# Query projection of the second attention inside the feed-forward chunks, W2's low parts loaded per tile, weights split tile by tile, sums inverted in attention

## What was changed

- The fourth stage goes. Its products, 12 for each of 32 tiles, run in `feed_forward`: the four tiles of a chunk during the next chunk, after the tiles in QUERY_AT, those of the last chunk behind the end. The finished x1 is split by ScalarE and GpSimd, and the rotation is done by VectorE from the product's bank.
- The turned cosines and sines are stored by the first project and loaded per chunk.
- Of W2's low parts four tiles are in SBUF; they are stored to DRAM in the first chunk and loaded per tile in the others.
- The weights are split piece by piece between the tiles of the first chunk (high on ScalarE, low on VectorE).
- The sums of the first three batches are inverted in the first attention, those of the last early in the feed-forward.
- In the causal attention VALUES_AFTER is (7, 7) in place of (4, 7), MOST and CALM are 1 and 200 in place of 2 and 100, and both diagonals of a pair are cleared ahead of the pair's sum.
- The loops over chunks in the feed-forward are unrolled.

```diff
 def project(nc, tag, sources, jobs, rope=None, turned=None):
...
+                        if turned is not None and g % NTILE == KT:
+                            sp.wait_ge(trig_ready, b * NCH + hf + 1)
+                            sp.dma_start(turned[bass.ds(b * NCH + hf, 1), :, :].rearrange("c p n -> p (c n)"),
+                                         trig[:, 0, :, :].rearrange("p a n -> p (a n)")).then_inc(trig_stored, 16)
...
+def attend(nc, tag, q, k, v, att, sums, mask=None, scan=None, inverse=None):
+    VALUES_AFTER = (7, 7) if causal else (4, 7)
+    MOST, CALM = (1, 200) if causal else (2, 100)
...
+                if inverse is not None and b >= 0 and quad == 1:
+                    for x in range(2):
+                        sp.wait_ge(sum_stored[x], 16 * QUADS * (b + 1))
+                    if b:
+                        sp.wait_ge(inverse_stored, 16 * b)
+                    sp.dma_start(packed[:, :], packed_lines(sums, b)).then_inc(packed_loaded, 16)
+                if inverse is not None and b >= 0 and quad == 2:
+                    sp.wait_ge(packed_ready, b + 1)
+                    sp.dma_start(packed_lines(inverse, b), packed[:, :]).then_inc(inverse_stored, 16)
...
-                if g + 2 < N:
-                    clear(g + 2)
+                for x in (g + 2, g + 3):
+                    if x < N:
+                        clear(x)
                 w, w2 = steps[g % NP][3], steps[(g + 1) % NP][3]
                 pool.wait_ge(used, g + 2)
                 to = probs[:, g % PROBS, :, w - w2:w]
                 nc.gpsimd.tensor_tensor(to, to, probs[:, (g + 1) % PROBS, :, 0:w2], ALU.add).then_inc(added, 1)
-                if g + 3 < N:
-                    clear(g + 3)
...
+def feed_forward(nc, tag, att, sums, inverse, x, w, out, w2_low, turned, q_out):
+    AHEAD = 3
+    LOWS = 4
+    SUMMED = (2, 9)
+    TOTALLED, MEAN, CENTRED, SQUARED, VAR, SCALED, SHIFTED = 1, 2, 2, 3, 4, 5, 6
+    HIGH_AT = (11, 15)
+    QUERY_AT = (3, 5, 9, 10)
+    TURN_AT = (4, 6, 10, 11)
+    PAIR_AT, PAIR_HIGH_AT, PAIR_LOW_AT, PAIR_STORED_AT = (6, 12), (7, 13), (8, 15), (9, 15)
...
+            def load_low(g):                                                   # SyncE
+                if g >= NCHUNK * FT:
+                    return
+                n, f = divmod(g - LOWS, FT)
+                sp.wait_ge(g_used[f % 2], outputs(n, f))
+                f = g % FT
+                sp.dma_start(w2_lo[:, f % LOWS, :].bitcast(FP32), w2_low[f, :, :]).then_inc(low_loaded[f % LOWS], 16)
...
+            for n in range(NCHUNK):                                            # SyncE
+                for f in range(FT):
+                    if n == 0 and f + AHEAD < SPLITS:
+                        if f + AHEAD + 2 < SPLITS:
+                            load_weights(f + AHEAD + 2)
+                        if f % 2 == 0 and f + AHEAD < 2 * WP:
+                            store_low((f + AHEAD) // 2)
+                    if n or f >= FT - AHEAD:
+                        load_low(n * FT + f + AHEAD)
+                    if f == 0 and n:
+                        store_x(n - 1)
+                    if f == SUMMED[0] + 1:
+                        load_piece(n + 1, 1)
+                    if n and f in PAIR_STORED_AT:
+                        store_queries(n - 1, PAIR_STORED_AT.index(f))
+                    if f == FT - AHEAD:
+                        load_piece(n + 2, 0)
+                        load_trig(n)
...
+            def turn(n, t):                                                    # VectorE
+                pair, x = divmod(t, 2)
+                places = pair_places(n, pair)
+                dve.wait_ge(q_ready, n * KT + t + 1)
+                for part, to in enumerate(places):
+                    nc.vector.scalar_tensor_tensor(to[:, x, :], query_bank(n, t), bq[:, t:t + 1], trig[:, part, :],
+                                                   ALU.add, ALU.mult).then_inc(q_turned, 1)
...
             def output(n, f):                                                  # TensorE
-                pe.wait_ge(w_ready, 2 * (f // WF) + 2)
+                if n == 0:
+                    pe.wait_ge(w_ready, 2 * (f // WF) + 2)
+                else:
+                    pe.wait_ge(low_loaded[f % LOWS], 16 * ((n - 1) * (FT // LOWS) + f // LOWS + 1))
                 pe.wait_ge(g_ready[f % 2], n * (FT // 2) + f // 2 + 1)
...
+            def query_tile(n, t):
+                pe.wait_ge(x_split, (n + 1) * KT)
+                if n or t:
+                    pe.wait_ge(q_turned, 2 * (n * KT + t))
+                c = slice(t * P, (t + 1) * P)
+                product(query_bank(n, t), [(wq_hi[:, k, c], wq_lo[:, k, c]) for k in range(KT)],
+                        [(y_hi[:, n % 2, k, :], y_lo[:, n % 2, k, :]) for k in range(KT)], True, True).then_inc(q_ready, 1)
...
+            for n in range(NCHUNK):
+                hidden(n, 0)
+                for f in range(FT):
...
+                    if f + 1 < FT:
+                        hidden(n, f + 1)
+                    output(n, f)
+                    if n and f in QUERY_AT:
+                        query_tile(n - 1, QUERY_AT.index(f))
+            last_queries(NCHUNK - 1)
...
-    project(nc, "q1", [(x1, None)], [("r", 0, a["Wq1"], a["bq1"], (q1h, q1l))], rope)
```

More of the change, by code:

```diff
@@ L474, in attend @@
     SCANS = 8
+    INVERTED = [(b + 1) * QUADS + 2 for b in range(B - 1)]
     SCAN = B * KB // SCANS
@@ L566, in deal @@
                 if pair >= 0 and x in VALUES_AFTER:
-                    now += CHANGE + spread(steps[(2 * pair + VALUES_AFTER.index(x)) % NP][3])
+                    now += CHANGE + sum(spread(steps[(2 * pair + y) % NP][3]) for y in range(2) if VALUES_AFTER[y] == x)
             if pair >= 1:
@@ L583, in attend @@
         sum_sb = m.sb("sum_sb", [P, 2, CH])
+        packed = m.sb("packed", [P, P])
         ones = m.sb("ones", [P, DH])
@@ L971, in program @@
                             scores(u, masked)
-                        if x in VALUES_AFTER:
-                            values(2 * pair + VALUES_AFTER.index(x))
+                        for y in range(2):
+                            if VALUES_AFTER[y] == x:
+                                values(2 * pair + y)
                     if pair:
@@ L1056, in feed_forward, with of_chunk @@
         x_ready = m.sem("x_ready")
-        stored = m.sems("stored", KT)
+        x_hi_ready = m.sem("x_hi_ready")
+        x_split = m.sem("x_split")
+        x_stored = m.sems("x_stored", KT)
+        trig_loaded = m.sem("trig_loaded")
+        q_ready = m.sem("q_ready")
+        q_turned = m.sem("q_turned")
+        q_summed = m.sem("q_summed")
+        q_hi_ready = m.sem("q_hi_ready")
+        q_lo_ready = m.sem("q_lo_ready")
+        q_stored = m.sems("q_stored", 2)
         block = m.block()
-        DVE_STEPS = SPREAD + 2 + KT
+        def of_chunk(n):
+            b, hf = divmod(n, NCH)
+            return slice(b * D, (b + 1) * D), slice(hf * CH, (hf + 1) * CH)
@@ L1061, in raw_piece, with split_places @@
         def raw_piece(k):
             half = w_raw[:, k % 2 * KT // 2:(k % 2 + 1) * KT // 2, :].rearrange("p a n -> p (a n)")
-            return half.rearrange("p (k n) -> p k n", k=KT if k % 2 == 0 else WF)
-        def at(slot, step):
-            return [p for p in range(PIECES) if START[p] + step == slot]
+            return half.rearrange("p (k n) -> p k n", k=KT if k < 2 * WP and k % 2 == 0 else WF)
+        def split_places(k):
+            c = k // 2
+            if k >= 2 * WP:
+                part = slice((k - 2 * WP) * WF, (k - 2 * WP + 1) * WF)
+                return wq_hi[:, part, :], wq_lo[:, part, :]
+            if k % 2 == 0:
+                part = slice(c * WF * P, (c + 1) * WF * P)
+                return w1_hi[:, :, part], w1_lo[:, :, part]
+            return w2_hi[:, c * WF:(c + 1) * WF, :], w2_lo[:, c % 2 * WF:(c % 2 + 1) * WF, :]
@@ new lines, in pair_places, with query_bank, outputs @@
+        def pair_places(n, pair):
+            if n == NCHUNK - 1 and pair == 1:
+                spare = aux[:, :, :, :].rearrange("p a k n -> p (a k n)").rearrange("p (a n) -> p a n", n=CH)
+                return spare[:, 0:2, :], spare[:, 2:4, :]
+            return cosed[:, :, :], sined[:, :, :]
+        def query_bank(n, t):
+            if n == NCHUNK - 1:
+                return (hid[:, 0, :], hid[:, 1, :], stat[:, :], q_bank[:, :])[t]
+            return q_bank[:, :]
+        def outputs(n, f):
+            return n * (FT // 2) + f // 2 + 1
@@ L1070, in _, with load_x @@
         @block.sync
         def _(sp):
-            def load_x(b, c):
-                sp.dma_start(xin[:, :, :], x[bass.ds(b * D, D), c].rearrange("(k p) n -> p k n", p=P)).then_inc(x_loaded, 16)
-            def load_inverse(b, c, p):
+            def load_x(r, p):
+                rows, cols = of_chunk(r)
+                c = slice(cols.start + p * PT, cols.start + (p + 1) * PT)
```

(259 more changed lines are left out.)

275 lines of the change are left out of this document (125 added, 150 removed).

## What the kernel has to compute

```python
# layer 0: 16 heads of 32
Q, K, V = q @ Wq.T + bq, k @ Wk.T + bk, k @ Wv.T + bv
scores = where(causal, einsum('bhqd,bhkd->bhqk', Q_, K_) / D_HEAD ** 0.5, -1e9)
att = einsum('bhqk,bhkd->bhqd', softmax(scores), V_)
att_h = layer_norm(att + q, ln_g, ln_b)
x1 = gelu(att_h @ W1.T + b1) @ W2.T + b2 + att_h          # 512 -> 2048 -> 512
# layer 1, query = x1, key = value = ctx
q = apply_rope(x1 @ q_w + q_b, query_pos); k = apply_rope(ctx @ k_w, key_pos)
attn = softmax(where(attn_mask, -inf, einsum('bhnc,bhmc->bhnm', q, k) * SCALE))
out = einsum('bhnm,bhmd->bhnd', attn, ctx @ v_w + v_b) @ proj_w + proj_b + x1
```

## Baseline

| | us |
|---|---|
| median of 3 runs | 3317.46 (3316.67 to 3324.09) |
| the profiled execution's own time | 3321.69 |
| its span in the profile | 3320.1 |
| TensorE busy | 2944.4 (89% of the span) |
| VectorE busy | 1960.4 (59%) |
| GpSimd busy | 1470.8 (44%) |
| ScalarE busy | 1289.1 (39%) |

### One profiled run, no edit

How to read it: one execution, slowest core, us unless ns; L and a number is a source line. 1 busy time by engine, 2 the same in 40 slices (tenths; PEclk the granted TensorE clock), 3 DMA queues, 4 the chain that set the end, 5 groups by cost and what they waited for, 6 DMA issues and landing times. The chain is left out here.

```text
span 3320.1 us, 42862 instructions
## 1 busy us (share of the span) xinstructions
PE 2944.4 (89%) x15496; PEld 1900.2 (57%) x15496; DVE 1960.4 (59%) x3048; ACT 1289.1 (39%) x2321; POOL 1470.8 (44%) x668
## 2 busy tenths in 40 slices
PE   4999997999999935999999995629999999999947
PEld 3888874444445414888788884524444444444436
DVE  6565655666666535545445454757777777777533
ACT  1222212555555521222222221214666666666611
POOL 4232312656655520011100014446876877866655
PEclk8999995999999967999999998868999999999979
DMA  5565655444444223111111113555242424242059
GB/s 201 192 206 192 207 169 134 115 116 115 109 103 106 65 89 102 51 51 51 33 38 51 51 51 107 173 163 124 63 91 68 99 55 112 55 99 55 17 177 300
DMA packets 237131, 361.86 MB, mean 109 GB/s; under 512 B 19761, under 2 KB 127794, under 8 KB 236978
## 3 DMA queue, kind: packets, MB, share of 16 engines
q1 hardware_dynamic: 207346, 273.76, 30.1%
q0 software_dynamic: 19904, 68.73, 6.7%
q10 hardware_dynamic: 9728, 17.31, 1.5%
HBM read 240.71 MB, written 118.49 MB: 108 GB/s over the span
## 5 line engine op out<-in xcount | busy, mean ns | idle before, releaser
L810 ACT ACTIVATE att_probs<-att_t_bank 128x512 f32<-128x512 f32 (+3 forms) x1792 | 866.0, 555 | 629.0 <-PE att_t_bank L913 623.4
L763 POOL TENSOR_TENSOR att_probs<-att_probs 128x2048 f32<-128x2048 f32 (+1 forms) x224 | 884.8, 3950 | 492.4 <-PE att_acc L931 490.4
L841 DVE TENSOR_REDUCE att_row_max<-att_s_bank 128x1 f32<-128x512 f32 (+3 forms) x1024 | 637.8, 634 | 332.1 <-PE att_s_bank L892 253.1
L892 PE MATMUL att_s_bank<-att_ks,att_qs 96*128 96x512 f32 (+3 forms) x1792 | 727.9, 428 | 64.9 <-DMA att_ks<-scratch_k1l 42.9
L913 PE MATMUL att_t_bank<-att_qs,att_ks 97*128 97x512 f32 (+3 forms) x1792 | 675.6, 398 | 13.6 <-DMA att_qs<-att_neg_max 10.6
L892 PEld LDWEIGHTS att_s_bank<-att_ks,att_qs 96*128 96x128 f32 x1792 | 344.6, 197 | 485.2 <-DVE att_unit_max L841 155.8
L841 DVE TENSOR_REDUCE att_unit_max<-att_s_bank 128x1 f32<-128x512 f32 (+3 forms) x768 | 473.8, 617 | 171.2 <-PE att_s_bank L872 127.7
L931 PE MATMUL att_acc<-att_probs,att_vs 128*32 128x512 f32 (+3 forms) x3584 | 439.2, 563 | 22.5 <-POOL att_probs L750 22.4
L913 PEld LDWEIGHTS att_t_bank<-att_qs,att_ks 97*128 97x128 f32 x1792 | 339.7, 195 | 84.2 <-ACT att_probs L810 37.7
L1143 POOL TENSOR_TENSOR ffn_y_lo<-ffn_h,ffn_y_hi 128x1024 fp32r<-128x1024 f32 x18 | 43.5, 2418 | 685.0 <-ACT ffn_y_hi L1173 685.0
L1190 ACT ACTIVATE ffn_gelu<-ffn_hid,ffn_b 128x512 f32<-128x512 f32 x128 | 88.3, 690 | 530.4 <-PE ffn_hid L1310 530.3
(11 more groups left out here) (139 smaller groups left out, 4044.1 us busy)
## 6 DMA issues: line engine op xcount, KB each, us to landing
scratch_v<-proj_full SPq DMA_DIRECT2D x64, 256.0 KB
att_qs<-scratch_q0h SPq DMA_DIRECT2D x64, 256.0 KB, 6.9
att_ks<-scratch_k0h SPq DMA_DIRECT2D x32, 512.0 KB, 10.1
att_vs<-scratch_v SPq DMA_DIRECT2D x32, 512.0 KB, 4.9
scratch_att<-att_att_sb ACTq DMA_DIRECT2D x64, 256.0 KB, 3.5
att_qs<-scratch_q1h SPq DMA_DIRECT2D x64, 256.0 KB, 7.5
att_ks<-scratch_k1h SPq DMA_DIRECT2D x32, 512.0 KB, 9.7
q_raw<-scratch_x POOLq DMA_DIRECT2D x10, 1024.0 KB, 9.5
```

The lines of the kernel that those rows point to most:

```text
L763: nc.gpsimd.tensor_tensor(to, to, probs[:, (g + 1) % PROBS, :, 0:w2], ALU.add).then_inc(added, 1)
L810: nc.scalar.activation(probs[:, g % PROBS, h, 0:w], t_bank[:, u % TBANKS, 0:w], ACT.Exp, scale=SCALE).then_inc(exps, 1)
L841: nc.vector.tensor_reduce(to[:, half % 2, h * HT + t:h * HT + t + 1], s_bank[:, i % SBANKS, 0:w], AX.X, ALU.max).then_inc(s_free, 1)
L892: last = nc.tensor.matmul(to[:, 0:w], qs[0:ROWS, n % RING, hf, h, t * P:(t + 1) * P], ks[0:ROWS, n % RING, h, k0:k0 + w], start=True, stop ...
```

## Measured

The edit saved 3.6% of the run time.

The changed kernel takes 3199.8 us (median of four, 3193.0 to 3213.7) against 3319.9 us before: ratio 0.9643, 95% interval 0.9608 to 0.9678, that is 120 us faster. The time lies in the forecast range, 30 us above the forecast of 3170.

The account below looks back on a forecast made before the run. The prediction took TensorE to bound the kernel, with the loss lying between stages. It summed 3317 - 92 (queries) - 40 (feed-forward start) - 15 (first attention) = 3170 us, range 3125 to 3220.

Parts of the forecast that it names:

- the query projection: Between feed-forward and second attention: 336 of the stage's 384 products move into the chunks, 134 us in place of 227, -92 us.
- The tail: Behind the last feed-forward chunk: eviction and split 5 us, 48 products 10.8 us, wait for the keys unchanged at 42.9 us.
- The start of the feed-forward: There the 27.8 us wait for split weights and some 12 of 35.9 us before the first statistic go: -40 us.
- The first attention: There value products move behind all eight scores of a pair; most of 22.4 us waiting for cleared diagonals goes: -15 us.
- The strongest objection: In the chunks, W2's low parts, loaded 112 times, each 1.4 us late: 157 us, kernel about 3328 us; slower given 0.03.

## Afterwards

### Why the prediction was right, and 30 us too low

**Main cause: the query projection no longer stands alone.** The forecast said that a stage of 227 us, of which its products need only 86, would be replaced by 75.6 us of products inside chunks that TensorE already ran without gaps, and a tail: -92 us. With the projection alone taken out of the chunks and put back as a stage, the changed kernel took 3288.7 us in place of 3199.8: 89 of the 120 us are this step. In its parts, by the traces: 226.9 us between the feed-forward and the second attention with the stage, 50.9 without, and 83.2 us more in the chunks, together 92.8.

That this lies so near the forecast is in part luck: two sizes were off and cancelled. The tail is 50.9 us and not 59. Of its parts (4.0 us until the first split is done, 13.6 for the 48 products, 33.3 of waiting for the keys), the wait had been taken as unchanged at 42.9; why it shrank was not taken apart. The 48 products took 13.6 us and not 10.8, since the granted clock is 0.50 for the first twelve of them, 0.43 us each. In the chunks the other 336 cost 83.2 us and not 75.6; of the extra 7.6 us, 6.8 stand in the trace as waits of TensorE marked "issue" at the first output product of each of seven chunks: 8.9 us with the queries, 2.1 us without. In each of the seven the product starts 0.1 us after VectorE has split the chunk's first tile, and beside the split of x1 that GpSimd now does for the queries this takes VectorE 1.65 us, in place of 0.69 where the queries are a stage. One of the seven, with the queries and then without:

```profile
1447.55 1.46 POOL L1280 TENSOR_TENSOR ffn_y_lo<-ffn_w_raw,ffn_y_hi 128x512 fp32r<-128x512 f32 x1
1447.91 1.65 DVE L1488 TENSOR_TENSOR ffn_g_lo<-ffn_gelu,ffn_g_hi 128x512 fp32r<-128x512 f32 x1
1449.66 0.47 PE L1543 MATMUL ffn_acc<-ffn_g_hi,ffn_w_hi 128*128 128x512 f32 x1 [1.26 <-issue]
```

```profile
1441.00 0.69 DVE L1467 TENSOR_TENSOR ffn_g_lo<-ffn_gelu,ffn_g_hi 128x512 fp32r<-128x512 f32 x1
1441.80 0.47 PE L1503 MATMUL ffn_acc<-ffn_g_hi,ffn_w_hi 128*128 128x512 f32 x1 [0.31 <-issue]
```

**The start of the feed-forward: right, slightly better than said.** Forecast was -40 us, by splitting weights between tiles and by loading the first inverses instead of making them. The kernel with the query stage put back has the same products as before and takes 776.7 us for the feed-forward in place of 821.3: -44.6 us. In the list of waits 83.9 us at the start (35.9 + 27.8 + 10.6 + 9.6) became 44.0 there, and 44.8 in the changed kernel (16.3 + 9.2 + 9.1 + 0.6 + 9.6): the 27.8 us for the weights are gone, and the wait before the first statistic fell from 26.6 to 16.3 us. In the later chunks TensorE's waits stay as they were, 11.4 us before and 11.7 with the query stage put back; so the unrolled loops, which no run tried alone, show no gain there.

**The first attention: the step that failed.** The forecast took -15 us from the new order of work (the products with the values behind all eight scores of a pair, both diagonals cleared ahead of the sum), and counted the inversion of the sums inside the attention as a gain for the start that costs nothing here. The attention did not get 15 us shorter but 5 us longer in the profile (686.4 against 681.1): these 20 us are the larger part of the 30. The order gives what was said: with the inversion moved out of the way, the attention takes 684.6 us in the old order and 666.0 in the new one, 18.6 us less in the trace and 12.9 us in the medians. Not all of that need be the waits for the diagonals: between 560 and 565 us of the span TensorE runs at 0.50 of its clock in the old order (20 products) and at 1.00 in the new one (45 products), and no run separates the two. What was not in the sum is the inversion's price: with the reciprocal and its store one quad of heads later, and nothing else altered, the kernel takes 3177.3 us in place of 3199.8, 22.5 us less. In the old order the same move gives 30.6 us and leaves an attention of 684.6 us, against 681.1 before the change. No run has the new order without the inversion, so what the later place still costs was not measured. What the inversion bought is at most some 10 us, by which the wait before the first statistic of the feed-forward fell (26.6 to 16.3 us); the weights, split later, may have a share in that.

How it costs so much is to be read from one of its three places. VectorE meets, in its stream of row maxima, a reciprocal whose data are still under way. From the timeline of the changed kernel:

```profile
762.32 1.32 SPq L731 DMA_DIRECT2D att_packed<-scratch_sum  x1
...
778.55 0.95 DVE L892 RECIPROCAL att_packed<-att_packed 128x128 f32<-128x128 f32 x1 [7.85 <-DMA att_packed<-scratch_sum]
...
780.10 0.79 PE L924 MATMUL att_s_bank<-att_ks,att_qs 96*128 96x512 f32 x1 [7.94 <-DVE att_row_max L869]
```

The load of 64 KB is issued behind the queries, keys and values of the next heads and a 512 KB piece of the mask, and is there 16 us later. VectorE stands still for 7.85 us, TensorE, whose score banks it empties, for 7.94 us. Windows of the same stretch (busy us of TensorE, its weight loads, VectorE, ScalarE and GpSimd, then TensorE's clock, DMA share, GB/s):

```profile
765.00:770.00 5.00, 5.00 (x38) 2.36 (x37) 3.33 (x6) 3.52 (x8) 0.14 (x1) 1.00 1.03 215
770.00:775.00 5.00, 2.17 (x13) 1.20 (x9) 0.28 (x1) 2.57 (x5) 4.99 (x2) 1.00 1.03 244
775.00:780.00 5.00, 0.00 (x0) 0.00 (x0) 1.45 (x3) 0.00 (x0) 0.00 (x0) 0.66 0.36 121
780.00:785.00 5.00, 4.90 (x18) 2.80 (x22) 3.41 (x7) 1.96 (x4) 0.63 (x1) 0.50 0.01 2
785.00:790.00 5.00, 5.00 (x34) 2.31 (x27) 1.57 (x4) 1.34 (x4) 2.79 (x1) 0.81 0.00 0
790.00:795.00 5.00, 5.00 (x38) 2.48 (x37) 2.61 (x7) 1.86 (x6) 5.00 (x4) 1.00 0.00 0
```

DMA is full until TensorE has stopped, and after the stop TensorE comes back at 0.50 of its clock (1.2 in place of 2.4 GHz): 18 products in the 5 us behind it, against 38 in the window from 765 us, before the stop. Behind the two other stops (2.9 and 4.3 us) the windows show 0.55 and 0.50. With the later inversion the reciprocals wait for nothing, and the same stretch runs at the full clock:

```profile
775.00:780.00 5.00, 5.00 (x40) 2.67 (x33) 2.62 (x6) 2.19 (x5) 5.00 (x4) 1.00 0.00 0
780.00:785.00 5.00, 4.94 (x42) 2.77 (x40) 3.54 (x8) 3.59 (x9) 2.55 (x4) 1.00 0.01 3
```

So TensorE's waits for the row maxima fell from 17.7 to 2.6 us (-15.1), and the attention by 20.4; an estimate from these two leaves some 5 us for the lowered clock and small waits. The Trainium skill, page "TensorE: Matmul & The Clock Gate", section "Loop structure matters more than you think", warns of long DMA waits between matmuls, behind which the clock drops to half; the trace agrees (0.50 behind 7.94 us of idle time, though here TensorE waited for VectorE and VectorE for the DMA). The Trainium skill, page "DMA: Bandwidth & Descriptors", section "Queues, rings and completion order", says that descriptors of one ring are taken in order; that fits the 16 us of a 64 KB load behind the larger ones, but no run here moved the load in its queue.

**The strongest objection did not come true.** The low parts of W2, loaded per tile, were feared to come late. They land in 2.7 us (the median on the profile's page), and none of TensorE's waits in the chunks is put down to them; the one wait at a product that needs them ends 0.1 us after VectorE's split, as told above.

The sum of what was measured: -89 (queries), -45 (start), -13 to -19 (order), +22 (inversion) is -125 to -131 us by these pieces, against 120 measured. What is left over is some 5 to 11 us. The same first attention took 686.4 us in the changed kernel's trace and 692.9 in the one with the query stage, so the runs' spread may hold most of it; it was not taken apart further.

### What to carry to other kernels

A stage that TensorE could do in 86 us but that holds it for 227 is worth most when its products move into a neighbour that already runs without gaps; there they cost their products and a few us at the seams. A small, rare job handed to an engine inside a tight loop must find its data landed: a reciprocal of 1 us, waiting three times for a 64 KB load, took more time (22 us) than its earlier place can have saved at the start of the next stage (some 10 us by the waits), and asking for the data one round later gave these 22 us back. When work is moved "out of the way", the stretch that receives it has to be priced as carefully as the one that loses it.

### What the hardware showed unexpectedly

The loss was larger than the waits. 14.9 us of waits of VectorE at three places became 22.5 us of kernel time in the new order, and 26.7 us of such waits (three places, up to 10.1 us) became 30.6 us in the old one; after each of the three stops in the new order, TensorE ran at about half its clock (0.50 to 0.55 in windows of 5 us) before it was back at full.

VectorE's split of a 128x512 tile, the difference of two tiles in SBUF, took 0.69 us with GpSimd quiet and 1.65 us beside a split of the same size on GpSimd, with 1.1 us of overlap, at the start of each of seven chunks. In the kernel before, where GpSimd adds to x1 at that point in every other chunk, the same split takes 1.65 us in those chunks and 0.69 in the others.
